# Linear attention of a conv-attention hybrid: 64-row fp32 halves in place of stacked f32r high and low parts

## The edit

- `s`, `q` and `e` stay fp32. The normalised tokens had been written twice side by side already; their transpose fills 128 rows with two copies of `s`, which ScalarE now copies once. Q is loaded with heads 0 to 3 on rows 0 to 63 and heads 4 to 7 on rows 64 to 127; E is loaded twice and its transpose copied once. The splitting of Q, E, `s` and the query falls away.
- "query" makes two pairs at once with two fp32 matmuls, one on each half of the rows, into two banks. There are 8 of these instead of 16 queries. ScalarE copies the even pair's result, VectorE the odd one's, in one instruction of 128x256 each.
- "causal" is four fp32 matmuls of 64 rows, two for each head, each head in its own bank (three banks in turn). ScalarE copies the first head's 128x384, VectorE the second's. GpSimd masks the diagonal blocks once both are copied.
- "project es" is one fp32 matmul for each tile, the two tiles on different row halves.
- The heads of a pair are numbered differently; the sum's matmuls keep their shapes. `SCHEDULE` loses every second query and the splits of Q and E; the other pieces keep their order, save that the copy of E stands where its transpose was followed by the split.

```diff
-            sp.dma_start(q_in[:], Q.rearrange("h i j -> i h j")).then_inc(ld_q, 16)
-            sp.dma_start(e_in[:], E.rearrange("(m g) i k -> (g i) m k", g=2)).then_inc(ld_e, 16)
+            for half in range(2):
+                sp.dma_start(q_in[C * half:C * (half + 1)].rearrange("p m g j -> p (m g) j"),
+                             Q[PAIRS * half:PAIRS * (half + 1)].rearrange("h i j -> i h j")).then_inc(ld_q, 16)
+            for copy in range(2):
+                sp.dma_start(e_in[:, :, copy, :], E.rearrange("(m g) i k -> (g i) m k", g=2)).then_inc(ld_e, 16)
...
-                    for hh, rows in enumerate((slice(0, C), slice(C, P))):
-                        nc.scalar.activation(q_stack[rows, i % QS, hh, :], banks[Q_BANK[i % 2]][rows, 0:TOKENS],
-                                             ACT.Copy).then_inc(qhi_done, 1)
+                    nc.scalar.activation(qs[:, i % QS, :], banks[Q_BANK[0]][:, 0:TOKENS], ACT.Copy).then_inc(q_by_act, 1)
...
-                    nc.scalar.activation(omega[:, i % OM, 0:2].rearrange("p d h t -> p (d h t)"),
-                                         banks[DIAG_BANK[i % 2]][:], ACT.Copy).then_inc(diag_done, 1)
-
-                    act.wait_ge(off_filled, i + 1)
-                    nc.scalar.activation(omega[:, i % OM, 2].rearrange("p h t -> p (h t)"),
-                                         banks[OFF_BANK][:, 0:2 * P], ACT.Copy).then_inc(off_done, 1)
+                    nc.scalar.activation(omega[:, i % OM, 0, 0:3].rearrange("p d t -> p (d t)"),
+                                         banks[OM_BANK[2 * i % 3]][:, 0:3 * P], ACT.Copy).then_inc(om_by_act, 1)
...
-                if name == "copy query":
-                    for hh, (rows, other) in enumerate(((slice(0, C), slice(C, P)), (slice(C, P), slice(0, C)))):
-                        dve.wait_ge(qhi_done, 2 * i + hh + 1)
-                        last = nc.vector.tensor_tensor(q_stack[other, i % QS, hh, :], banks[Q_BANK[i % 2]][rows, 0:TOKENS],
-                                                       q_stack[rows, i % QS, hh, :].bitcast(FP32), ALU.subtract)
-                    last.then_inc(qlo_done, 1)
+                if name == "copy query" and i % 2 == 1:
+                    dve.wait_ge(q_filled, i + 1)
+                    if i >= QS:
+                        dve.wait_ge(om_filled, 2 * (i - QS) + 2)
+                    nc.vector.tensor_copy(qs[:, i % QS, :], banks[Q_BANK[1]][:, 0:TOKENS]).then_inc(q_by_dve, 1)
+                if name == "mask":
+                    dve.wait_ge(om_filled, 2 * i + 2)
+                    if i >= OM:
+                        dve.wait_ge(r_done, i - OM + 1)
+                    nc.vector.tensor_copy(omega[:, i % OM, 1, 0:3].rearrange("p d t -> p (d t)"),
+                                          banks[OM_BANK[(2 * i + 1) % 3]][:, 0:3 * P]).then_inc(om_by_dve, 1)
...
-                        two_pass(bank_of(use, i)[:], [part[:, tile(TILES * i + u)] for part in s_parts],
-                                 [Es[:]] * 2).then_inc(is_filled(use, i), 1)
+                    for u in range(TILES):
+                        use, rows = f"es{u}", slice(C * u, C * (u + 1))
+                        nc.tensor.matmul(bank_of(use, i)[:], sT[rows, tile(TILES * i + u)], eT[rows, :],
+                                         start=True, stop=True).then_inc(is_filled(use, i), 1)
...
-                    if i >= 2:
-                        pe.wait_ge(qlo_done, i - 1)
-                    two_pass(banks[Q_BANK[i % 2]][:, 0:TOKENS],
-                             [Qs[:, 2 * pair:2 * pair + 2].rearrange("p h j -> p (h j)")] * 2,
-                             [part[:, img(b)] for part in s_parts]).then_inc(q_filled, 1)
+                    if i >= 1:
+                        wait_query(pe, 2 * i - 2)
+                        wait_query(pe, 2 * i - 1)
+                    for half in range(2):
+                        rows = slice(C * half, C * (half + 1))
+                        nc.tensor.matmul(banks[Q_BANK[half]][:, 0:TOKENS], q_in[rows, m].rearrange("p g j -> p (g j)"),
+                                         sT[rows, img(b)], start=True, stop=True).then_inc(q_filled, 1)
...
-                    if i >= 2:
-                        pe.wait_ge(diag_done, i - 1)
-                    two_pass(banks[DIAG_BANK[i % 2]][:, 0:2 * P], u[0], at[0])
-                    two_pass(banks[DIAG_BANK[i % 2]][:, 2 * P:4 * P], u[1], at[1]).then_inc(diag_filled, 1)
-                    if i >= 1:
-                        pe.wait_ge(off_done, i)
-                    two_pass(banks[OFF_BANK][:, 0:2 * P], u[0], at[1]).then_inc(off_filled, 1)
+                    wait_query(pe, i)
+                    for head in (2 * i, 2 * i + 1):
+                        if head >= 3:
+                            wait_omega(pe, head - 3)
+                    for u in range(2):
+                        for hh in range(2):
+                            rows = slice(C * hh, C * (hh + 1))
+                            last = nc.tensor.matmul(banks[OM_BANK[(2 * i + hh) % 3]][:, TOKENS * u:TOKENS + P * u],
+                                                    sT[rows, tile(TILES * b + u)], qs[rows, i % QS, P * u:TOKENS],
+                                                    start=True, stop=True)
+                            if u == 1:
+                                last.then_inc(om_filled, 1)
```

More of the change, by code:

```diff
@@ L61 @@
      ("score", 1), ("copy qk", 2), ("score", 2), ("copy prob", 0), ("exp", 1), ("exp", 2), ("attend", 0),
-     ("residual 1", 0), ("copy v", 3), ("split q", 0), ("transpose e", 0), ("transpose prob", 1),
-     ("normalise 1", 0), ("split e", 0), ("split q", 1), ("copy prob", 1), ("transpose prob", 2), ("copy prob", 2),
+     ("residual 1", 0), ("copy v", 3), ("transpose e", 0), ("copy e", 0), ("transpose prob", 1),
+     ("normalise 1", 0), ("copy prob", 1), ("transpose prob", 2), ("copy prob", 2),
@@ L64 @@
      ("transpose s", 0), ("stack s", 0), ("attend", 1), ("residual 1", 1), ("query", 0), ("split w", 0),
-     ("query", 1), ("project es", 0), ("copy query", 0), ("copy es", 0), ("causal", 0), ("normalise 1", 1),
-     ("copy query", 1), ("query", 2), ("attend", 2), ("mask", 0), ("copy query", 2), ("transpose s", 1),
-     ("causal", 1), ("stack s", 1), ("query", 3), ("sum", 0), ("mask", 1), ("query", 4), ("residual 1", 2),
+     ("project es", 0), ("copy query", 0), ("copy es", 0), ("causal", 0), ("normalise 1", 1),
@@ L68 @@
+     ("copy query", 1), ("query", 1), ("attend", 2), ("mask", 0), ("copy query", 2), ("transpose s", 1),
+     ("causal", 1), ("stack s", 1), ("sum", 0), ("mask", 1), ("query", 2), ("residual 1", 2),
      ("project qk", 3), ("copy query", 3), ("copy qk", 3), ("causal", 2), ("sum", 1), ("project es", 1),
-     ("copy query", 4), ("mask", 2), ("normalise 1", 2), ("query", 5), ("copy es", 1), ("copy query", 5),
+     ("copy query", 4), ("mask", 2), ("normalise 1", 2), ("copy es", 1), ("copy query", 5),
@@ L70 @@
      ("causal", 3), ("score", 3), ("sum", 2), ("transpose s", 2), ("mask", 3), ("causal", 4), ("exp", 3),
-     ("query", 6), ("sum", 3), ("mask", 4), ("stack s", 2), ("copy sum", 0), ("transpose prob", 3), ("query", 7),
+     ("query", 3), ("sum", 3), ("mask", 4), ("stack s", 2), ("copy sum", 0), ("transpose prob", 3),
      ("causal", 5), ("split w", 1), ("sum", 4), ("copy query", 6), ("copy prob", 3), ("copy query", 7),
-     ("untranspose sum", 0), ("mask", 5), ("attend", 3), ("causal", 6), ("query", 8), ("split w", 2), ("mask", 6),
@@ L74 @@
-     ("residual 2", 0), ("residual 1", 3), ("sum", 5), ("split gate", 0), ("causal", 7), ("query", 9),
+     ("untranspose sum", 0), ("mask", 5), ("attend", 3), ("causal", 6), ("query", 4), ("split w", 2), ("mask", 6),
+     ("residual 2", 0), ("residual 1", 3), ("sum", 5), ("split gate", 0), ("causal", 7),
      ("copy query", 8), ("normalise 2", 0), ("mask", 7), ("split w", 3), ("normalise 1", 3), ("project es", 2),
-     ("query", 10), ("sum", 6), ("copy es", 2), ("transpose s", 3), ("sum", 7), ("copy query", 9), ("stack s", 3),
+     ("query", 5), ("sum", 6), ("copy es", 2), ("transpose s", 3), ("sum", 7), ("copy query", 9), ("stack s", 3),
@@ L77 @@
      ("copy query", 10), ("copy sum", 1), ("transpose s2", 0), ("stack s2", 0), ("causal", 8),
-     ("untranspose sum", 1), ("query", 11), ("query", 12), ("mask", 8), ("residual 2", 1), ("causal", 9),
+     ("untranspose sum", 1), ("query", 6), ("mask", 8), ("residual 2", 1), ("causal", 9),
      ("copy query", 11), ("mask", 9), ("project es", 3), ("causal", 10), ("normalise 2", 1), ("sum", 8),
-     ("copy es", 3), ("transpose s2", 1), ("copy query", 12), ("mask", 10), ("query", 13), ("stack s2", 1),
@@ L81 @@
-     ("causal", 11), ("copy query", 13), ("query", 14), ("gate", 0), ("sum", 9), ("mask", 11), ("split w", 4),
-     ("gate exp", 0), ("query", 15), ("gate top", 0), ("copy query", 14), ("causal", 12), ("gate weights", 0),
```

(114 more changed lines are left out.)

## What the kernel has to compute

```python
def _L1_attn_ref(s, Q, E):
    n_t = s.shape[1]
    qs = jnp.einsum('bti,hij->bhtj', s, Q)           # "query"
    Omega = jnp.einsum('bhtj,buj->bhtu', qs, s)      # "causal"
    mask = jnp.tril(jnp.ones((n_t, n_t), dtype=s.dtype))
    Omega = Omega * mask                             # "mask"
    es = jnp.einsum('hij,buj->bhui', E, s)           # "project es"
    r = jnp.einsum('bhtu,bhui->bti', Omega, es)      # "sum"
    return r
...
t = t + _L1_attn_ref(_ln_t(t), L1_attn_Q, L1_attn_E)
t = t + _L1_ffn_ref(_ln_t(t), ...)                   # experts: "up", "expert", "down"
```

## Where the time went without the edit

| | |
|---|---|
| time, median of 2 runs | 128.39 us (127.34 to 129.44) |
| the profiled execution's own time | 128.06 us |
| its span, first to last instruction | 126.3 us |
| PE busy (TensorE, matmuls) | 109.4 us, 87% |
| DVE busy (VectorE) | 93.3 us, 74% |
| ACT busy (ScalarE) | 70.4 us, 56% |
| POOL busy (GpSimd) | 62.3 us, 49% |
| mean granted TensorE clock, share of full speed | 0.973 |

### Its profile

How to read it: one execution, slowest core, us unless ns; L and a number is a source line. 1 busy time by engine, 2 the same in 40 slices (tenths; PEclk the granted TensorE clock), 3 DMA queues, 4 the chain that set the end, 5 groups by cost and what they waited for, 6 DMA issues and landing times.

```text
span 126.3 us, 2050 instructions
## 1 busy us (share of the span) xinstructions
PE 109.4 (87%) x616; PEld 75.1 (59%) x616; DVE 93.3 (74%) x257; ACT 70.4 (56%) x155; POOL 62.3 (49%) x79
## 2 busy tenths in 40 slices
PE   0429784999999985998999989899989999999992
PEld 0229674798878843877666654435545555555491
DVE  0337799788966999998866699998969565757541
ACT  4135875577969863895959353558335333335130
POOL 6540002253226774266247568945656688484710
PEclk9999998569999999999999999999999999999999
DMA  1499999400000000000004999000004997000102
GB/s 22 49 184 178 187 184 162 62 5 0 3 0 0 0 5 0 0 0 5 0 9 132 388 436 371 8 5 0 0 10 162 424 423 322 0 5 0 42 0 42
DMA packets 11631, 12.08 MB, mean 96 GB/s; under 512 B 6085, under 2 KB 10325, under 8 KB 10853
## 3 DMA queue, kind: packets, MB, share of 16 engines
q1 hardware_dynamic: 11524, 11.91, 34.5%
q0 software_dynamic: 96, 0.04, 0.7%
HBM read 11.63 MB, written 0.33 MB: 95 GB/s over the span
## 4 chain that ended last, share of the span: by engine, by line
PE 44%; DVE 32%; issue 10%; ACT 6%; DMA 4%; SPq 2%; DVEq 0%; ACTq 0%
PE bank L713 13%; PE bank L714 11%; PE bank L888 7%; DVE q_stack L624 5%; DMA x_in<-in_x 4%; DVE uu L677 4%; PE bank L774 3%; PE bank L830 3%; PE bank L719 2%; DVE s L525 2%; DVE sd L525 2%; DVE hid L691 2%; ACT q_stack L460 2%; ACT sil L490 2%; DVE uu L683 2%
## 5 line engine op out<-in xcount | busy, mean ns | idle before, releaser
L400 POOL TENSOR_TENSOR hid<-uu,dbc 128x512 f32<-128x512 f32 x24 | 30.9, 1307 | 15.6 <-DVE uu L677 14.1
L490 ACT ACTIVATE sil<-bank 128x512 f32<-128x512 f32 x32 | 19.0, 597 | 22.4 <-PE bank L714 22.3
L713 PE MATMUL bank<-s2T,w_hi 128*128 128x512 f32 x64 | 27.0, 422 | 1.5 <-DVE uu L677 1.3
L714 PE MATMUL bank<-s2T,w_lo 128*128 128x512 f32 x64 | 25.1, 393 | 0.0
L677 DVE TENSOR_TENSOR uu<-bank,sil 128x512 f32<-128x512 f32 x24 | 16.1, 688 | 9.3 <-ACT sil L490 9.2
L713 PEld LDWEIGHTS bank<-s2T,w_hi 128*128 128x128 f32 x64 | 12.0, 187 | 13.4 <-issue 4.2
L390 POOL TENSOR_SCALAR_AFFINE_SELECT omega<-omega 128x512 f32<-128x512 f32 x16 | 10.1, 636 | 16.2 <-ACT omega L466 16.2
L888 PE MATMUL bank<-hid,w_in 128*64 128x512 f32 x60 | 15.7, 614 | 0.0
L374 POOL TENSOR_TENSOR rstd<-veps,neg_half 128x2 f32<-128x2 f32 x8 | 5.6, 696 | 17.6 <-DVE veps L518 17.5
L624 DVE TENSOR_TENSOR q_stack<-bank,q_stack 64x256 fp32r<-64x256 f32 x32 | 13.5, 422 | 0.8
L830 PE MATMUL bank<-omega,es 128*64 128x256 f32 (+1 forms) x128 | 13.9, 339 | 0.0
(11 more groups left out here) (129 smaller groups left out, 180.5 us busy)
## 6 DMA issues: line engine op xcount, KB each, us to landing
dbc<-dispatch_scratch SPq DMA_DIRECT2D x6, 1024.0 KB, 9.2
w_in<-in_L_ffn_w SPq DMA_DIRECT2D x5, 512.0 KB, 9.6
dbc<-dispatch_scratch SPq DMA_DIRECT2D x4, 512.0 KB, 4.5
out<-x SPq DMA_DIRECT2D x4, 64.0 KB, 1.7
x_in<-in_x SPq DMA_DIRECT2D x1, 192.0 KB, 4.9
q_in<-in_L_attn_Q SPq DMA_DIRECT2D x1, 128.0 KB, 5.4
e_in<-in_L_attn_E SPq DMA_DIRECT2D x1, 128.0 KB, 6.1
x_in<-in_x SPq DMA_DIRECT2D x1, 64.0 KB, 2.0
```

What stands on the lines that cost most here:

```text
L400: nc.gpsimd.tensor_tensor(hid[:, i % HID], uu[:, i % UU], dbc[:, e, :], ALU.mult).then_inc(hid_done, 1)
L490: nc.scalar.activation(sil[:, i % SIL], banks[U1_BANK[i % 2]][:], ACT.Silu).then_inc(sil_done, 1)
L713: nc.tensor.matmul(dst, weights[0], moving[0], start=True, stop=False)
L714: return nc.tensor.matmul(dst, weights[1], moving[1], start=False, stop=True)
```

## On the chip

Slower: a run takes 7.5% more time than it did.

| | before | after |
|---|---|---|
| time, median | 127.53 us (125.66 to 129.44, 10 runs) | 138.06 us (135.79 to 141.96, 11 runs) |
| ratio to before | | 1.0754, 95% interval 1.0668 to 1.0839 |
| span of the profiled execution | 126.3 us | 136.7 us |
| mean granted TensorE clock | 0.973 | 0.946 |
| first expert product of the first half starts at | 66.96 us | 76.94 us |

What follows compares the result with a forecast made beforehand. The busiest engine's load falls little and TensorE's grows a little; the shorter hand-over and a free ScalarE, against VectorE's omega copies, take 3.4 us off, giving 125.0 us. Range 119.5 to 131.5.

Steps and rivals of the forecast that it cites:

- a causal product on row halves: On TensorE, four fp32 matmuls with the sum's columns: about 0.8 us if row halves overlap, against about 0.7 for six f32r passes.
- The merged query and es: On TensorE: a query for two pairs should take 0.53 us for 0.47, es 1.07 us for 0.93.
- the extra work: TensorE over the stage: 16 x 0.1 + 8 x 0.06 + 4 x 0.14 = 2.6 us more.
- the other side: Row halves do not overlap, TensorE gets some 19 us more, a third hidden: 141 us; slower by over 2% had chance 0.23.
- Loads of VectorE and ScalarE: VectorE loses 13.5 and some 3 us, gets 12.3, wins 4 at most; ScalarE has 16 us less.
- The wait between query and causal product: Falls from two copies and two subtractions, 1.2 us or more along the chain, to one copy of 0.4 us.
- the omega copies: On VectorE, new copies in order behind its normalisations, set against the gain; 16 of 128x384 at about 0.56 us each.

## Review

### Why the prediction was wrong

**The main cause.** The kernel went from 127.53 to 138.06 us because a query for two pairs (the merged query) waits for the copies of two pairs, and the second of these stands late in VectorE's fixed order, behind normalisations and the copy of es. TensorE stood still 8.3 us there in five waits, and in the profiled execution its granted clock fell to 0.50 (1.2 of 2.4 GHz) behind two of them. Moving that one copy forward in VectorE's order, with nothing else undone, cut the waits to 0.3 us and gave 128.80 us; going back to one query for each pair, with fp32 on row halves kept, gave 126.48 us. The loss of 7.5% became 1.4% in the one case and a gain of 0.7% in the other.

The two traces say how the loss divides. From 20 us to the experts' first product, which begins at 66.96 us before and at 76.94 us after, TensorE's idle time grew from 3.46 to 10.13 us, by 6.7, and its busy time from 43.52 to 46.82 us, by 3.3. The full-speed time that the granted clock withheld from 20 to 60 us grew from 3.4 us (0.66 from 20 to 30 us) to 6.9 us, by 3.5, about as much as the busy time grew. With the waits filled by idle matmuls the kernel took 134.19 us (132.11 to 136.53, four runs). So about 4 us of the loss are the clock's, a figure that four scattered runs leave rough, and the larger part is the waiting itself.

**TensorE's work.** The prediction said that a causal product on row halves would take about 0.8 us if the halves overlap as column halves do. It took 0.85 us at full clock, and the sum of the same columns 0.80. The Trainium skill, "TensorEngine Tiling (Array Packing)", section Key Properties, says that different tiles can run their weight loads and matmuls in parallel; this trace agrees, for the two products of a merged query took 0.43 us together, as long as one alone with one query for each pair. The merged query and es were even shorter than foreseen, 0.43 us for 0.53 and 0.86 for 1.07. With the prediction's own count the extra work is about 16 x 0.15 - 8 x 0.04 - 4 x 0.07 = 1.8 us in place of 2.6, an estimate. The time named for the other side, 141 us from halves that do not overlap, came near the measured one for the wrong reason: that was luck.

**Loads of VectorE and ScalarE.** The prediction summed what VectorE gains (at most 4 us) and ScalarE (16 us). In the profiles VectorE went from 93.3 to 86.0 us, 7.3 less, and ScalarE from 70.4 to 56.2, 14.2 less. ScalarE's size was nearly right; VectorE gained more. Neither was worth much: with one query for each pair put back, where these savings are all present and TensorE's waits hold none for the query's copy, the kernel is 0.7% faster than before (ratio 0.9934, 0.9889 to 0.9979), where 3.4 us were forecast. TensorE is then busy 10.00 of 10 us from 30 to 40 us and VectorE 5.20: there TensorE is the limit, and its work had not fallen.

**The step that failed.** "The wait between query and causal product falls from two copies and two subtractions ... to one copy of 0.4 us." The prediction took the length of the operations for the length of the wait, and it had no term at all for the wait of the next query until both of its banks are copied out. That term, put at nothing, measured 8.3 us. A fixed order counts from the place of an instruction, not from its length: before, the query at this place needed the copy of one pair, two queries back; after, the query at the same place needs the copy of one pair more, which in VectorE's order comes later. The prediction did see that new VectorE work stands "in order behind its normalisations", but said it of the omega copies, which TensorE waited for only 0.7 us, and gave it no time. Giving those copies to ScalarE left 6.7 of the 8.3 us of waiting for the query in place. Even so the kernel took 131.21 us, with a mean granted clock of 0.987 against 0.946; it is one run, so how much VectorE's load itself adds to the loss stays open.

What stands in VectorE's order could have been read before the change. The prediction said that the chain of waits from 40 to 50 us runs mostly over the query's parts. Of the pieces of that chain in the trace before, the query's copies and subtractions are 2.5 us and VectorE's residuals and normalisations 5.7 us (start, us, what):

```profile
42.72 0.96 DVE veps L518
...
45.17 0.42 DVE q_stack L624
45.60 0.43 DVE q_stack L624
...
46.32 0.68 DVE s L525
...
47.33 1.47 DVE sd L525 x2
```

Here `veps`, `s` and `sd` belong to the normalisations, and `q_stack` to the query. It was behind such pieces that the merged query's second copy came to stand.

**The clock** had no place in the sum at all. Of the five waits, those that ended at 25.3 and 53.6 us (1.7 and 2.8 us long) were followed by half speed, and with the waits filled by idle matmuls that half speed was gone: they cost more than their length.

### What to carry to other kernels

When two small products are merged into one on an engine with a fixed order, the merged one inherits the later of the two dependences: list, for each buffer that it writes, who frees it and where that instruction stands in its own engine's order, before counting busy time. Move the freeing copies forward together with the merge, or leave the product in two. And where TensorE is the limit, a new wait costs its length and, as behind two of the five here, possibly half speed behind it, so look at the granted clock in short stretches wherever TensorE goes idle.

### What the runs showed of the hardware

Two fp32 matmuls on rows 0 to 63 and rows 64 to 127 overlap: four with 256, 256, 128 and 128 columns took 0.85 us, against 0.80 us for the same columns on halves of the output columns, also where products of the two kinds follow one another directly. Two of 256 columns took 0.43 us together, and one of them alone, with one query for each pair, 0.43 us as well. By that figure the four products of the causal product would take 1.28 us one after another (an estimate), so their overlap is not complete.

An idle TensorE does not always lose its clock. In the kernel changed, the clock fell to 0.50 behind idle stretches at 24 to 25 us and at 51 to 53 us, but not behind the 2.13 us of idle time before query 6. With omega copied by ScalarE, waits of 2.41 and 2.00 us before 49 and 55 us left the clock at 1.00. In the kernel before, it fell at about 21 us, behind 1.76 us of idle time, and stayed at 0.50 until after 27 us while TensorE was busy throughout. All five other kernels have an idle stretch of 1.59 us in the same place, before 19.2 to 19.6 us. With the odd pair's copy moved forward, and with the idle matmuls, the clock was down in the stretch from 20 to 22 us (0.76 and 0.59); in the other three it was still at 1.00 up to 24 us. Every fall seen stands behind idle time; which idle time is followed by one was not settled here.
